# Routed experts: hidden rows turned by VectorE in 32x32 blocks instead of by TensorE

### Which function is being tuned?

```python
# layer 0 (gelu); layer 1 is alike with silu
logits = jnp.einsum('bsd,ed->bse', x, w_router)
top_vals, top_idx = jax.lax.top_k(logits, 2)
router_weights = jax.nn.softmax(top_vals, axis=-1)
up = jnp.einsum('eud,bsd->bseu', w_up, x) + b_up
h = jax.nn.gelu(up, approximate=False)
down = jnp.einsum('edu,bseu->bsed', w_down, h) + b_down
sel = jnp.take_along_axis(down, top_idx[..., None], axis=2)
return jnp.einsum('bskd,bsk->bsd', sel, router_weights)
```

### Which lines change?

Seven of the eight 128x128 pieces of the up products are turned by VectorE straight from PSUM, as 16 instructions per tile, each of which turns seven 32x32 blocks (32 partitions x 224 elements) and writes them to another group of 32 partitions. ScalarE copies the eighth piece to SBUF and TensorE turns it. Since units then lie on partitions, the bias is a column per piece: it is loaded as 64 rows of 128, turned once by TensorE, and added inside ScalarE's activation, eight per tile. The copy of the turned x goes from VectorE to ScalarE. Tile 0 and tile 38 are copied whole by ScalarE and turned by TensorE. `up` now runs two tiles ahead with two PSUM buffers of 1024 columns, the gather four ahead, and the loop body holds two tiles.

```diff
@@ logit_phase
-                sp.dma_start(r.bias_up[:, :], w.b_up.broadcast_to([P, E * U])).then_inc(r.bias_loaded, 16)
+                sp.dma_start(r.bias_up[:, :], w.b_up.rearrange("o (m p) -> (o m) p", p=P)).then_inc(r.bias_loaded, 16)
...
@@ expert_phase
-def each_tile(engine, body, n):
-
-    body(0)
-    with engine.Fori(1, n) as j:
-        body(j)
+def each_pair_of_tiles(engine, body, n):
+
+    body(0, 0)
+    body(1, 1)
+    with engine.Fori(2, n, 2) as j:
+        body(j, 0)
+        body(j + 1, 1)
 
 
 def expert_phase(nc, g, tag, r, b_down, x_rows, ys, func):
...
-        raw = core.sb(f"{tag}_raw", [P, U])
-        hid = core.sb(f"{tag}_hid", [P, U])
-        hidT = core.sb(f"{tag}_hidT", [P, UC, P])
+        bias_upT = core.sb(f"{tag}_bias_upT", [P, E * UC])
+        raw = [core.sb(f"{tag}_raw{n}", [P, UC, P]) for n in range(2)]
+        rows = core.sb(f"{tag}_rows", [P, U])
+        piece = core.sb(f"{tag}_piece", [P, P])
+        hid = core.sb(f"{tag}_hid", [P, UC, P])
         y = core.sb(f"{tag}_y", [P, D])
-        up_bank = [core.ps(f"{tag}_u{n}") for n in range(2)]
-        t_bank = [core.ps(f"{tag}_t{n}") for n in range(2)]
+        up_bank = [core.ps(f"{tag}_u{n}", (P, U)) for n in range(2)]
         x_bank = core.ps(f"{tag}_x")
         y_bank = core.ps(f"{tag}_yb")
-        carrier, index_ready, raw_ready = (core.sem(f"{tag}_{n}") for n in ("carrier", "index_ready",
-                                                                            "raw_ready"))
-        xg_loaded, xgT_ps, xgT_ready, up_ps, hid_ready, hidT_ps, hidT_ready, down_ps, y_ready, y_stored = (
-            core.sem(f"{tag}_{n}") for n in ("xg_loaded", "xgT_ps", "xgT_ready", "up_ps", "hid_ready", "hidT_ps",
-                                             "hidT_ready", "down_ps", "y_ready", "y_stored"))
+        bias_bank = core.ps(f"{tag}_bb")
+        t_bank = core.ps(f"{tag}_t")
...
         CH = U // 512
-        last_tile = ROUTED - 1
+        QUAD = 32
+        QUADS = P // QUAD
+        WHOLE = ROUTED - 3
+        LAST = ROUTED - 1
+        BLOCKS = UC - 1
+        HALF = UC // 2
...
-                for j in range(3):
+                for j in range(4):
                     gather(j)
-                gather(3)
+                gather(4)
                 scatter(0)
-                with pool.Fori(1, ROUTED - 3) as j:
-                    gather(j + 3)
+                with pool.Fori(1, ROUTED - 4) as j:
+                    gather(j + 4)
                     scatter(j)
-                for j in range(ROUTED - 3, ROUTED):
+                for j in range(ROUTED - 4, ROUTED):
                     scatter(j)
                 pool.wait_ge(y_stored, ROUTED * 16)
 
...
                                                    g.ident[:, :])
                     last.then_inc(xgT_ps, 1)
 
-                def up(j):
+                def up(j, s):
                     e = pe.value_load(r.expert[0:1, bass.ds(j, 1)], min_val=0, max_val=E - 1)
                     pe.wait_ge(xgT_ready, j + 1)
-                    wait_reuse(pe, raw_ready, j * CH)
+                    wait_reuse(pe, raw_ready, j - 2)
+                    wait_reuse(pe, rows_ready, j - 1)
                     for c in range(CH):
                         for k in range(KC):
                             at = e * (KC * U) + (k * U + c * 512)
-                            last = nc.tensor.matmul(up_bank[c][:, :], xgT[:, k, :],
+                            last = nc.tensor.matmul(up_bank[s][:, c * 512:(c + 1) * 512], xgT[:, k, :],
                                                     g.w_up[:, bass.ds(at, 512)], start=k == 0, stop=k == KC - 1)
-                        last.then_inc(up_ps, 1)
+                    last.then_inc(up_ps, 1)
 
                 def turn(j):
-                    for c in range(CH):
-                        pe.wait_ge(hid_ready, j * CH + c + 1)
-                        if c == 0:
-                            wait_reuse(pe, hidT_ready, j * CH)
-                        for n in range(UC // CH):
-                            last = nc.tensor.transpose(t_bank[c][:, n * P:(n + 1) * P],
-                                                       hid[:, c * 512 + n * P:c * 512 + (n + 1) * P], g.ident[:, :])
-                        last.then_inc(hidT_ps, 1)
-
-                def down(j):
+                    pe.wait_ge(rows_ready, j + 1)
+                    nc.tensor.transpose(t_bank[:, 0:P], piece[:, :], g.ident[:, :]).then_inc(turned_ps, 1)
+
+                def turn_all(j, second):
+                    pe.wait_ge(rows_ready, j + 1)
+                    for n in range(UC):
+                        bank = bias_bank if n < HALF else second
+                        last = nc.tensor.transpose(bank[:, n % HALF * P:(n % HALF + 1) * P],
+                                                   rows[:, n * P:(n + 1) * P], g.ident[:, :])
+                    last.then_inc(turned_ps, 1)
+
+                def down(j, hid=hid):
                     e = pe.value_load(r.expert[0:1, bass.ds(j, 1)], min_val=0, max_val=E - 1)
                     wait_reuse(pe, y_ready, j)
-                    for c in range(CH):
-                        pe.wait_ge(hidT_ready, j * CH + c + 1)
-                        for n in range(c * UC // CH, (c + 1) * UC // CH):
-                            at = e * (UC * D) + n * D
-                            last = nc.tensor.matmul(y_bank[:, 0:D], hidT[:, n, :], g.w_down[:, bass.ds(at, D)],
-                                                    start=n == 0, stop=n == UC - 1)
+                    pe.wait_ge(hid_ready, j + 1)
+                    for n in range(UC):
+                        at = e * (UC * D) + n * D
+                        last = nc.tensor.matmul(y_bank[:, 0:D], hid[:, n, :], g.w_down[:, bass.ds(at, D)],
+                                                start=n == 0, stop=n == UC - 1)
                     last.then_inc(down_ps, 1)
 
+                pe.wait_ge(r.bias_loaded, 16)
+                nc.tensor.transpose(bias_bank[:, 0:E * UC], r.bias_up[:, :], g.ident[0:E * UC, 0:E * UC])\
+                    .then_inc(bias_ps, 1)
                 pe.wait_ge(g.experts_loaded, (r.layer + 1) * 2 * E * 16)
                 take(0)
-                up(0)
+                up(0, 0)
                 take(1)
-
-                def tile(j):
-                    turn(j)
-                    up(j + 1)
-                    take(j + 2)
+                up(1, 1)
+                take(2)
+                pe.wait_ge(bias_ready, 1)
+                turn_all(0, t_bank)
+
+                def tile(j, s):
+                    up(j + 2, s)
+                    take(j + 3)
                     down(j)
-
-                each_tile(pe, tile, last_tile - 1)
-                turn(last_tile - 1)
-                up(last_tile)
-                down(last_tile - 1)
-                turn(last_tile)
-                down(last_tile)
+                    turn(j + 1)
+
+                each_pair_of_tiles(pe, tile, WHOLE)
+                up(LAST, 0)
+                down(WHOLE)
+                turn(LAST - 1)
+                turn_all(LAST, x_bank)
+                down(LAST - 1)
+                down(LAST, raw[0])
 
             @block.scalar
             def _(act):
-                def activate(j):
+                def take(j):
+                    act.wait_ge(xgT_ps, j + 1)
+                    wait_reuse(act, up_ps, j)
+                    nc.scalar.activation(xgT[:, :, :], fold(x_bank[:, 0:KC * P], KC), ACT.Copy)\
+                        .then_inc(xgT_ready, 1)
+
+                def keep_rows(j):
+                    act.wait_ge(up_ps, j + 1)
                     for c in range(CH):
-                        act.wait_ge(raw_ready, j * CH + c + 1)
-                        if c == 0:
-                            wait_reuse(act, hidT_ps, j * CH)
-                        nc.scalar.activation(hid[:, c * 512:(c + 1) * 512], raw[:, c * 512:(c + 1) * 512], func)\
-                            .then_inc(hid_ready, 1)
-
-                each_tile(act, activate, ROUTED)
+                        last = nc.scalar.activation(rows[:, c * 512:(c + 1) * 512],
+                                                    up_bank[0][:, c * 512:(c + 1) * 512], ACT.Copy)
+                    last.then_inc(rows_ready, 1)
+
+                def keep_piece(j, s):
+                    act.wait_ge(up_ps, j + 1)
+                    act.wait_ge(turned_ps, j)
+                    nc.scalar.activation(piece[:, :], up_bank[s][:, BLOCKS * P:U], ACT.Copy).then_inc(rows_ready, 1)
+
+                def activate(j, s):
+                    e = act.value_load(r.expert[0:1, bass.ds(j, 1)], min_val=0, max_val=E - 1)
+                    act.wait_ge(raw_ready, j)
+                    wait_reuse(act, down_ps, j)
+                    for n in range(UC):
+                        src = raw[s][:, n, :] if n < BLOCKS else t_bank[:, 0:P]
+                        if n == BLOCKS:
+                            act.wait_ge(turned_ps, j + 1)
```

(130 more changed lines are left out.)

### Where does the old version spend its time?

The page is one execution under the profiler, slowest core; times in us unless marked ns, Lnnn a source line. Parts: engine busy times, 40 slices in busy tenths (PEclk is TensorE's granted clock), DMA queues, the critical chain, the costliest instruction groups (busy, mean ns, idle before and its releaser), DMA issues. The chain is left out here.

```text
span 2181.7 us, 37723 instructions
## 1 busy us (share of the span) xinstructions
PE 1591.2 (73%) x9274; PEld 1045.4 (48%) x9275; DVE 1385.0 (63%) x4509; ACT 799.4 (37%) x1710; POOL 679.4 (31%) x903
## 2 busy tenths in 40 slices
PE   5979999579999947856565666566554258999990
PEld 4855555446776624433333333333332155666760
DVE  2544444444444435899999999999999443444436
ACT  1214444111111103747575757575765221111110
POOL 1321111023223214234444444444543402323221
PEclk9999999689999965878686868786765578999995
DMA  7400000311111124000000000000020051011103
GB/s 261 149 5 11 10 10 6 117 41 33 32 34 33 30 87 154 6 1 7 1 6 1 6 1 6 1 6 1 6 116 1 0 198 49 31 34 34 31 29 116
DMA packets 57878, 92.69 MB, mean 42 GB/s; under 512 B 5968, under 2 KB 47760, under 8 KB 57232
## 3 DMA queue, kind: packets, MB, share of 16 engines
q1 hardware_dynamic: 40944, 61.70, 8.1%
q0 software_dynamic: 7488, 20.46, 3.0%
q10 hardware_dynamic: 9312, 9.18, 1.4%
HBM read 74.81 MB, written 16.52 MB: 42 GB/s over the span
## 5 line engine op out<-in xcount | busy, mean ns | idle before, releaser
L1453 PE MATMUL c_t<-ident,c_prob 128*128 128x128 f32 x512 | 113.0, 360 | 305.8 <-POOL c_prob L1252 305.7
L1940 DVE MATCH_REPLACE8 w_up<-c_top,w_up 128x256 f32<-128x256 f32 x768 | 308.2, 408 | 1.6 <-issue 1.5
L1252 POOL TENSOR_TENSOR c_prob<-w_up,c_prob 128x512 f32<-128x512 f32 x128 | 162.6, 1270 | 447.6 <-ACT c_prob L1809 447.6
L2441 ACT ACTIVATE e_hid<-e_raw 128x512 f32<-128x512 f32 x156 | 98.3, 630 | 529.7 <-DVE e_raw L2471 529.7
L1936 DVE MAX8 c_top<-w_up 128x8 f32<-128x256 f32 x768 | 286.5, 413 | 3.3 <-DVE c_top L1936 3.2
L2391 PE MATMUL e_u<-w_up,e_xgT 128*128 x624 | 285.6, 601 | 1.9 <-DVE e_xgT L2451 1.4
L2412 PE MATMUL e_yb<-w_down,e_hidT 128*128 x1248 | 282.5, 379 | 1.1 <-DVE e_hidT L2459 1.1
L2412 PEld LDWEIGHTS e_yb<-w_down,e_hidT 128*128 128x128 f32 x1248 | 231.2, 190 | 30.7 <-issue 2.5
L1453 PEld LDWEIGHTS c_t<-ident,c_prob 128*128 128x128 f32 x512 | 72.9, 179 | 349.1 <-POOL c_prob L1252 291.5
L2471 DVE TENSOR_TENSOR e_raw<-e_u,r_bias_up 128x512 f32<-128x512 f32 x156 | 107.9, 692 | 147.3 <-PE e_u L2391 147.3
L1809 ACT ACTIVATE c_prob<-w_up,c_neg_max 128x256 f32<-128x256 f32 x256 | 115.8, 500 | 193.0 <-DVE w_up L1940 192.9
(11 more groups left out here) (315 smaller groups left out, 2841.1 us busy)
## 6 DMA issues: line engine op xcount, KB each, us to landing
w_up<-in_L_up SPq DMA_DIRECT2D x16, 1024.0 KB, 14.1
w_down<-in_L_down SPq DMA_DIRECT2D x16, 1024.0 KB, 12.0
r_bias_up<-in_L_b_up SPq DMA_DIRECT2D x2, 4096.0 KB, 18.6
c_cT<-in_ctxT SPq DMA_DIRECT2D x16, 256.0 KB, 2.7
x_rows<-x_all SPq DMA_DIRECT2D x2, 2048.0 KB, 8.9
w_down<-ys SPq DMA_DIRECT2D x16, 256.0 KB, 3.0
k_rows<-ys ACTq DMA_DIRECT2D x16, 256.0 KB, 2.8
x_all<-in_x ACTq DMA_DIRECT2D x1, 2048.0 KB, 13.0
```

The lines of the kernel that those rows point to most:

```text
L1252: nc.gpsimd.tensor_tensor(prob[:, u % 2, :, :], kept[:, u % 2, :, :], prob[:, u % 2, :, :], ALU.subtract).then_inc(c_p_ready, 1)
L1453: last = nc.tensor.transpose(t_bank[:, c:c + P], prob[:, u % 2, h, kt * P:(kt + 1) * P], g.ident[:, :])
L1940: last = nc.vector.match_replace(rest[:, u % 2, h, :], top8[:, u % 2, h, r, :], src[h], NEG)
L2441: nc.scalar.activation(hid[:, c * 512:(c + 1) * 512], raw[:, c * 512:(c + 1) * 512], func)\
```

### How fast was the old version?

| | |
|---|---|
| median of 3 runs | 2184.01 us (2182.69 to 2188.93) |
| the profiled execution, its own time | 2183.49 us |
| span of its trace | 2181.7 us |
| TensorE busy in the span | 1591.2 us (73%) |
| VectorE busy | 1385.0 us (63%) |
| ScalarE busy | 799.4 us (37%) |
| up products (`e_u`), 624 records | 285.6 us busy |
| down products (`e_yb`), 1248 records | 282.5 us busy |
| VectorE bias addition to 128x512 (`e_raw`) x156 | 107.9 us, 692 ns each |
| VectorE copy of turned rows 128x512 (`e_hidT`) x156 | 100.6 us, 686 ns each |
| ScalarE function on 128x512 (`e_hid`) x156 | 98.3 us, 630 ns each |

### Faster or slower?

Change in run time: +0.96%.

| | before | after |
|---|---|---|
| median, us | 2183.35 (4 runs, 2182.04 to 2188.93) | 2205.55 (4 runs, 2203.34 to 2207.18) |
| ratio | | 1.0096, 95% interval 1.0075 to 1.0117: slower by 1% |
| span of the profiled execution, us | 2181.7 | 2204.8 |
| TensorE busy, us | 1591.2 | 1552.0 |
| VectorE busy, us | 1385.0 | 1638.3 |

The page after, part 5 (busy, mean of one, idle time just before and what ended it): the new block transposes, the down and up products, the eight activations per tile and the copy of the eighth piece.

The account below looks back on a forecast made before the run. TensorE was taken as the limit; its work falls 0.77 us per tile, but it waits about 0.35 us in a new ring, so 0.4 us times 76 tiles saves about 31 us: 2152 us, range 2124 to 2195.

Parts of the forecast that it names:

- The limit before: In the expert stages TensorE was taken as the limit: busy for the whole window, one tile taking 7.99 us.
- The ring: Per tile: TensorE's one transpose, ScalarE's piece copy, eight VectorE block transposes, result addition, next down products; put at 7.6 us.
- the pace of a block transpose: VectorE's time for each of the eight ahead of the result addition: 0.30 to 0.38 us, likeliest 0.33.
- The rival: VectorE block transposes of 0.42 us or more plus 0.2 register load: 8.5 us per tile, about 2223 us; slower 0.18.
- The floor: TensorE's own work falls 0.77 us to 7.22 us per tile, over about 76 tiles: 2126 us, not fully expected.

### Why the prediction of a faster kernel was wrong

The forecast was 2152 us, with 0.73 on faster; the change made the kernel slower, 2205.55 us against 2183.35, outside the range of 2124 to 2195.

**Main cause.** The change makes VectorE turn seven pieces of each tile in 16 narrow block transposes, and eight of them stand ahead of the addition that frees the down products' PSUM bank. TensorE's down products wait in each tile for this result addition. That ring takes 8.28 us per tile where the kernel before took 7.99: 0.38 (transpose of the eighth piece until ScalarE starts) + 0.28 (its copy) + 0.12 + 3.37 (eight block transposes) + 0.42 (addition) + 0.15 + 3.56 (down products). With only the addition moved ahead of all 16 transposes the kernel took 2151.7 us, 54 us less than the changed kernel, with the same work on every engine.

**The limit before: right.** The prediction took TensorE as the limit. In the kernel before it was busy for 100 of 100 us in the middle of the expert stage, and taking most of its turn away did lower its busy time, by 39 us over the kernel. But 54 us of waiting came in ahead of the down products.

**The ring: right in its shape, and its other links right in part by luck.** The prediction named the ring link by link and put all links but the block transposes at 4.95 us; they measured 4.91. That close a fit comes from errors that cancel. The transpose with its hand-over was put at 0.51 us and took 0.38; the two later hand-overs were put at 0.15 and took 0.27. Down and turn were put at 3.57, where the 0.11 for the turn had been counted already in the first link; the down products took 3.56 all the same and not 3.46, because their first weight load could no longer start ahead.

**The step that failed: the pace of a block transpose.** It was taken as 0.30 to 0.38 us, likeliest 0.33, from VectorE's additions and back-to-back copies of the kernel before. It is 0.42 to 0.43 us. The eight on the ring took 3.37 us, not 2.64; the ring was 8.28 us, not 7.6, and a gain of 0.4 us per tile became a loss of 0.3. An error of 0.09 us per instruction turned the sign, since each tile has eight of them on the ring.

**Why it is slower than 0.33.** The copies that the estimate came from all begin at partition 0: two of 512 columns took 1.29 us, less than twice the 0.69 of one, and the second started 0.08 us before the first had ended (median over the pairs of the kernel before). The block transposes change their group of 32 partitions at each instruction, and each starts only when the one before has ended (0.01 us after it, by the medians of the records). Where each four in a row read one group and wrote one group, the same number of transposes, of the same size, followed each other after 0.32 us on average within the four and after 0.38 at the change, and the kernel took 2154.61 us, about the time forecast. It didn't matter whether they wrote their own group or the one next door (2155.3 us in one run, on a chip where the kernel before took 2181.98); a change of the group that is read delays like a change of the one that is written (2207.99 us in one run on that chip, with the order of the sixteen turned round). Plain copies in place of the transposes, with the same changes of group, went at 0.40 us and gave 2195.15 us: turning itself costs about 0.03 us.

The delay shows on both sides, reading and writing; its price here is 0.12 us per instruction (0.42 to 0.43 against 0.30 to 0.31 where neither it nor the one before changed a group).

**The rival: the right reason, with too much on top.** The way to a slower kernel that was named, a transpose of 0.42 us or more, is what came. The prediction gave this case 2223 us, since it added 0.2 us for a register load ahead of the addition. Without that term its own sum gives 8.31 us per tile and about 2208 us, close to the 2205.55 measured. The 0.2 us was an estimate, and in the changed kernel the load cost nothing visible: the addition started within 0.01 us of the end of the eighth transpose (611.13 to 611.14). Only in the kernel with four wide transposes did VectorE stand still there, for 0.27 us (614.34 to 614.61), without a wait that the profile names.

**The floor: not reached in any run.** The prediction put TensorE's own work at 7.22 us per tile. With four block transposes of 128 partitions in place of sixteen of 32, VectorE's transposes no longer held TensorE, and the kernel took 2142.83 us, with 7.31 and 7.37 us per tile in turn in the first layer. There the down products started 0.24 us after the eighth activation in every tile but the last: a ring through ScalarE's copy and activations, which the prediction counted only as ScalarE's load of about 3.5 us, set the tile. Since the first weight load of the down products had to wait as well, they took 3.55 us up to the next transpose, against 3.46 where they did not wait.

### What carries over to other kernels?

When work moves from the engine that is the limit to one that has time, its total there says little: here VectorE still stood idle for about 1 us per tile and the kernel still got slower. Follow the ring through the engine's own order, and put the short instruction that frees a bank ahead of the long batch and not in its middle; here that alone turned 1% slower into 1.6% faster than before. Behind the first ring a second one can lie close by: here the one through ScalarE's eight activations stood at 7.31 us per tile, though ScalarE was busy for only 42% of a window in the stage.

A pace read from back-to-back instructions that all begin at partition 0 did not hold here for a batch of narrow ones: estimated at 0.33 us, it was 0.42 to 0.43 where the partition group changed at every instruction, and 0.32 within four that kept it. Before a copy's or an addition's pace is used for such a batch, look at whether they change partition groups between them.

### What did the hardware show that was not expected?

- VectorE, 32x224 float32 from PSUM to SBUF: block transposes follow each other after 0.42 to 0.43 us if the partition group changes on either side at each instruction, and after 0.30 to 0.31 us if neither the instruction nor the one before it changed a group. Of the 0.12 us, 0.08 is a later start and 0.04 a longer record (medians of 411 and 371 ns over the two kernels).
- A block transpose of 128 partitions x 224 elements is recorded at 375 ns, and one of 32 partitions in its own group at 371 ns (medians): turning in sixteen narrow instructions cost 6.8 us of VectorE's time per tile, and in four wide ones, which leave each block in its own group, 1.4 us.
- Seven 128x128 pieces cost VectorE 6.8 us per tile in this form; TensorE had turned all eight in 0.88 us of its own time.
- Single ScalarE activations of 128x128 with a bias column cost 388 ns each by the records, but seven in a row took 2.15 us. Even so they were on the ring that set the tile once VectorE was out of the way.
